# The join of a graph layer also normalises, turns and sums its rows, and the experts are picked in the same block

## The diff under test

The join takes over the normalising, turning and summing of its rows, in groups of five tiles (U = 5). Group statistics are made when a group's five tiles are joined, the rows are normalised into buffers of the join's own, transposes of a tile run eight tiles behind its products, and each turned group is summed by itself. The picking of experts is a stage of the same block; the requests for the matrices are issued in it as soon as the two numbers are written, both first matrices ahead of both second ones, with a semaphore for each first matrix. The second matrices land in the room of `g1_values`. Dummy matmuls: 12 instead of 22 before the last layer, 10 instead of 12 after the join. The whole is in one part, without the barrier after the join.

```diff
-def stage_join(c, s, tag, normed, raw, factors, bias, acc):
+def stage_join(c, s, tag, normed, raw, factors, bias, acc, mean, rstd, rows_t):
+    RING, GROUPS, KC = 3, T // U, D // 128
+    STATS, NORMAL, TURN, SUM = 2, U + 2, U + 3, 2 * U + 4
+    LAST = T + 2 * U
...
+        def norm_stats(g):
+            here = slice(g * U, (g + 1) * U)
+            dve.wait_ge(stats_done, (g + 1) * U)
+            link(V.tensor_tensor(dm[:, :], st[:, here, 1], st[:, here, 4], ALU.subtract))
+            link(V.tensor_tensor(mean[:, here], st[:, here, 1], st[:, here, 4], ALU.add))
+            link(V.tensor_scalar(mean[:, here], mean[:, here], 0.5, None, ALU.mult))
+            link(V.tensor_tensor(dm[:, :], dm[:, :], dm[:, :], ALU.mult))
+            link(V.tensor_tensor(var[:, :], st[:, here, 2], st[:, here, 5], ALU.add))
+            link(V.scalar_tensor_tensor(out=var[:, :], in0=dm[:, :], scalar=D / 4.0, in1=var[:, :], op0=ALU.mult, op1=ALU.add))
+            V.tensor_scalar(var[:, :], var[:, :], 1.0 / D, LN_EPS, ALU.mult, ALU.add).then_inc(var_ready, 1)
+            dve.wait_ge(std_ready, g + 1)
+            link(V.reciprocal(rstd[:, here], std[:, :]))
+
+        def normalise(t):
+            if t >= U:
+                dve.wait_ge(turned, t - U + 1)
+            V.tensor_scalar(rows[:, t % U, :], acc[:, t, :], mean[:, t:t + 1], rstd[:, t:t + 1],
+                            ALU.subtract, ALU.mult).then_inc(normal, 1)
+
+        def sum_up(g):
+            dve.wait_ge(kept, (g + 1) * U)
+            V.tensor_reduce(sums[:, :, g], rows_t[:, :, g * U * P:(g + 1) * U * P], AX.X, ALU.add).then_inc(summed, 1)
+
+        for t in range(LAST + 1):
+            if t < T:
+                dve.wait_ge(multiplied, t + 1)
+                if t >= RING:
+                    dve.wait_ge(added, t - RING + 1)
+                V.tensor_tensor(raw[:, t % RING, :], ps[t % RING], bias, ALU.add).then_inc(biased, 1)
+            if 0 < t <= T:
+                add(t - 1)
+            if STATS <= t < T + STATS:
+                take_stats(t - STATS)
+            g, k = divmod(t - NORMAL, U)
+            if 0 <= g < GROUPS:
+                if k == 0:
+                    for j in range(U):
+                        if j == 0:
+                            norm_stats(g)
+                        if j < 2 or t >= T:
+                            normalise(g * U + j)
+                elif t - k < T and k <= 3:
+                    normalise(g * U + k + 1)
+            g, k = divmod(t - SUM, U)
+            if k == 0 and 0 <= g < GROUPS:
+                sum_up(g)
+
+    @stage.scalar
+    def _(act):
...
+            act.wait_ge(turned, t + 1)
+            nc.scalar.copy(rows_t[:, :, t * P:(t + 1) * P],
+                           ps_t[t % RING].rearrange("p (j r) -> p j r", j=KC)).then_inc(kept, 1)
...
     @stage.tensor
     def _(pe):
+        def turn(t):
+            if t == 0:
+                pe.wait_ge(*normed.bank_done(len(BANKS_OF) - 1))
+            pe.wait_ge(normal, t + 1)
+            if t >= RING:
+                pe.wait_ge(kept, t - RING + 1)
+            for j in range(KC):
+                last = nc.tensor.transpose(ps_t[t % RING][:, j * P:(j + 1) * P], rows[:, t % U, j * 128:(j + 1) * 128],
+                                           c.ident[0:P, 0:P])
+            last.then_inc(turned, 1)
+
+        for t in range(T + TURN):
+            if t < T:
...
+            if t >= TURN:
+                turn(t - TURN)

-def stage_pick_experts(c, s, tag, rows_ready, rows_t, router, bias, picked, picked_w):
+def stage_pick_experts(c, s, tag, sums, summed, router, bias, picked, picked_w, loads):
+    @stage.sync
+    def _(sp):
+        sp.wait_ge(picked_made, 1)
+        loads.start(sp, picked)
...
-        dve.wait_ge(*rows_ready)
-        link(V.tensor_reduce(mean[:, :], rows_t[:, :, :], AX.X, ALU.add))
+        dve.wait_ge(*summed)
+        link(V.tensor_reduce(mean[:, :], sums[:, :, :], AX.X, ALU.add))
...
-        link(V.tensor_copy(picked[:, :], top_i[0:1, 0:TOPK]))
+        V.tensor_copy(picked[:, :], top_i[0:1, 0:TOPK]).then_inc(picked_made, 1)

+class PickedWeights:
+    def start(self, sp, picked):
+        experts = [sp.value_load(picked[0:1, k:k + 1], min_val=0, max_val=EXPERTS - 1) for k in range(TOPK)]
+        for k, e in enumerate(experts):
+            sp.dma_start(self.w1[:, k, :, :], w1[ds(e, 1)].rearrange("a p j h -> (a p) j h")).then_inc(self.w1_in[k], 16)
+            sp.dma_start(self.b1[:, k, :], b1[ds(e, 1)].rearrange("a p j -> (a p) j")).then_inc(self.w1_in[k], 16)
+        for k, e in enumerate(experts):
+            sp.dma_start(self.w2[:, k * FC:(k + 1) * FC, :], w2[ds(e, 1)].rearrange("a p j h -> (a p) j h")).then_inc(self.w2_in, 16)
+            sp.dma_start(self.b2[:, k, :], b2[ds(e, 1), :].broadcast_to([P, D])).then_inc(self.b2_in, 16)

 def stage_shared_ffn(...):
...
-        hold_clock(c, 7, 22)
-        pe.wait_ge(w1_in, 64)
+        hold_clock(c, 7, FILL_WEIGHTS)                  # FILL_WEIGHTS = 12
         rise(0, first=True)                             # now waits for w1_in[0], then w1_in[1]
         pe.wait_ge(w2_scaled, TOPK)
         repeat(pe, T // U, body, last=True)

 layer 1, list of stages of the join's block:
-            stage_norm_stats(c, s, "f1", c.x, mean, rstd, taken=joined.stats),
-            stage_hold_clock(c, None, 3, 12))
+        stage_hold_clock(c, None, 5, FILL_PICK),        # FILL_PICK = 10
+        stage_pick_experts(c, s, "f1b", joined.sums, joined.summed, param["f1_router"], param["f1_bias"],
+                           picked, picked_w, loads))
```

More of the change, by code:

```diff
@@ L29 @@
 BUCKETS = T * T
+FILL_WEIGHTS, FILL_PICK = 12, 10
 WINDOW = 2
@@ L1918, in stage_project_on @@
     return stage
-def stage_join(c, s, tag, normed, raw, factors, bias, acc):
+def stage_join(c, s, tag, normed, raw, factors, bias, acc, mean, rstd, rows_t):
     nc = c.nc
     stage = Stage()
-    RING = 3
-    st = s.enter_context(nc.sbuf_tensor(tag + "_st", [P, T, 6], F32))
-    ps = [c.banks[b][0:P, 0:D] for b in (7, 0, 1)]
-    multiplied, biased, added, stats_done = (
-        c.semaphore(f"{tag}_{n}") for n in ("multiplied", "biased", "added", "stats_done"))
-    stage.stats = (st, stats_done)
+    RING, GROUPS, KC = 3, T // U, D // 128
+    STATS, NORMAL, TURN, SUM = 2, U + 2, U + 3, 2 * U + 4
+    LAST = T + 2 * U
+    sb = lambda n, shape: s.enter_context(nc.sbuf_tensor(f"{tag}_{n}", shape, F32))
+    st, dm, var, std = sb("st", [P, T, 6]), sb("dm", [P, U]), sb("var", [P, U]), sb("std", [P, U])
+    sums = sb("sums", [128, KC, GROUPS])
+    ps = [c.banks[b][0:P, 0:D] for b in (7, 0, 1)]
+    ps_t = [c.banks[b][:, 0:KC * P] for b in (2, 3, 4)]
+    rows = raw[:, RING:RING + U, :]
+    multiplied, biased, added, stats_done, chain, var_ready, std_ready, normal, turned, kept, summed = (
+        c.semaphore(f"{tag}_{n}") for n in ("multiplied", "biased", "added", "stats_done", "chain", "var_ready", "std_ready",
+                                            "normal", "turned", "kept", "summed"))
+    stage.sums, stage.summed = sums, (summed, GROUPS)
     @stage.vector
@@ L1936, in _ @@
         V = nc.vector
+        link = linker(dve, chain)
         def add(t):
@@ L1945, in take_stats @@
             V.bn_stats(st[:, t, :], acc[:, t, :]).then_inc(stats_done, 1)
-        for t in range(T):
[L1948 to L1958, removed]
+        def norm_stats(g):
[10 more added lines that the diff above has]
+            link(V.reciprocal(rstd[:, here], std[:, :]))
@@ new lines, in _, with root @@
+    @stage.scalar
+    def _(act):
+        def root(g):
+            act.wait_ge(var_ready, g + 1)
+            nc.scalar.activation(std[:, :], var[:, :], ACT.Sqrt).then_inc(std_ready, 1)
+        root(0)
+        for t in range(T):
+            g, k = divmod(t, U)
+            if k == 3 and g + 1 < GROUPS:
+                root(g + 1)
+            act.wait_ge(turned, t + 1)
+            nc.scalar.copy(rows_t[:, :, t * P:(t + 1) * P],
+                           ps_t[t % RING].rearrange("p (j r) -> p j r", j=KC)).then_inc(kept, 1)
@@ L1960, in _ @@
     @stage.tensor
     def _(pe):
-        for t in range(T):
-            pe.wait_ge(*normed.bank_done(min(len(BANKS_OF) - 1, t // BANK_TILES + (1 if t >= 2 else 0))))
+        def turn(t):
+            if t == 0:
+                pe.wait_ge(*normed.bank_done(len(BANKS_OF) - 1))
+            pe.wait_ge(normal, t + 1)
             if t >= RING:
[L1965 to L1968, removed]
+                pe.wait_ge(kept, t - RING + 1)
[3 more added lines that the diff above has]
+            last.then_inc(turned, 1)
@@ new lines, in _ @@
+        for t in range(T + TURN):
+            if t < T:
+                pe.wait_ge(*normed.bank_done(min(len(BANKS_OF) - 1, t // BANK_TILES + (1 if t >= 2 else 0))))
+                if t >= RING:
+                    pe.wait_ge(biased, t - RING + 1)
+                for n, (left, right) in enumerate(factors):
```

(87 more changed lines are left out.)

## What the kernel has to compute

```python
cat = jnp.concatenate([x_norm, relu_1, relu_2], axis=1)      # 3125 x (256 + 128 + 64)
x = x + jax.nn.relu(cat @ Wfc + bfc)                          # the join: 3125 x 256
...
r = _layernorm(x, axis=-1)                                    # rows r go to the last layer
logits = jnp.mean(r, axis=0) @ Wr + br                        # one choice for all rows
w = softmax(logits); scale = jnp.where(w * N > capacity, capacity / (w * N), 1.0)
top_w, top_i = jax.lax.top_k(softmax(w * scale), 2); top_w = softmax(top_w)
y = sum(top_w[k] * (gelu(r @ W1[top_i[k]] + b1[top_i[k]]) @ W2[top_i[k]] + b2[top_i[k]]) for k in (0, 1))
return x + layer_norm(y + r, gamma, beta)
```

## Baseline

| what | value |
|---|---|
| time, median of 3 (lowest to highest) | 2002.96 us (2000.27 to 2004.45) |
| the profiled execution's own time, and its span | 2005.28 us, 2003.5 us |
| TensorE busy in the span | 1478.2 us (74%) |
| join, first and last products | 1698.4 and 1760.2 us |
| the two picked numbers written by VectorE | 1793.40 us, for 0.16 us |
| first expert matrix requested | 1797.05 us |
| first product of the last layer | 1807.52 us |
| granted TensorE clock, 1700 to 1712 us | 0.50 |
| the same, 1722 to 1762 us | 1.00 |
| the same, 1772 to 1790 us | 0.50 |
| the same, 1800 to 1808 and 1808 to 1820 us | 0.92 and 0.77 |

### Its profile

The page is one execution under the profiler, slowest core; times in us unless marked ns, Lnnn a source line. Parts: engine busy times, 40 slices in busy tenths (PEclk is TensorE's granted clock), DMA queues, the critical chain, the costliest instruction groups (busy, mean ns, idle before and its releaser), DMA issues. The chain is left out here.

```text
span 2003.5 us, 35600 instructions
## 1 busy us (share of the span) xinstructions
PE 1478.2 (74%) x9520; PEld 1145.9 (57%) x9527; DVE 1094.2 (55%) x2238; ACT 660.3 (33%) x1716; POOL 620.2 (31%) x639
## 2 busy tenths in 40 slices
PE   0155325777777777756799999998289989969997
PEld 0033213655555545525699999997255544638996
DVE  8999988888887998955311111111730211452455
ACT  3344411555555222202244444443020100024443
POOL 0143204777777777734122222221000000000000
PEclk9955656899999998965799999999699999869999
DMA  4000002555555455551788888884625173000000
GB/s 124 0 16 23 26 1 76 169 169 172 170 170 171 127 132 136 134 69 65 278 319 318 311 321 318 310 316 170 188 92 205 65 230 115 0 24 25 14 26 26
DMA packets 103482, 281.64 MB, mean 141 GB/s; under 512 B 46054, under 2 KB 60520, under 8 KB 88313
## 3 DMA queue, kind: packets, MB, share of 16 engines
q1 hardware_dynamic: 76842, 208.19, 29.7%
q0 software_dynamic: 26560, 72.49, 13.1%
HBM read 234.37 MB, written 46.24 MB: 140 GB/s over the span
## 5 line engine op out<-in xcount | busy, mean ns | idle before, releaser
L1080 POOL DMA_INDIRECT g0a_got<-support,g0a_idx x440 | 419.6, 954 | 174.8 <-issue 129.5
L1155 PE MATMUL psum<-g0a_got,g0a_hot 128*125 128x256 f32 x880 | 256.9, 422 | 110.7 <-DMA g0a_got<-support,g0a_idx 101.7
L1155 PEld LDWEIGHTS psum<-g0a_got,g0a_hot 128*125 128x125 f32 x880 | 156.0, 197 | 194.5 <-DMA g0a_got<-support,g0a_idx 135.3
L2297 ACT ACTIVATE f0e_hidden<-psum,f_bias 128x128 f32<-128x128 f32 x448 | 160.2, 368 | 188.9 <-PE psum L2319 162.3
L2319 PE MATMUL psum<-f0e_rows_t,f0e_weights 128*128 128x128 f32 x1792 | 215.2, 278 | 9.1 <-ACT f0e_hidden L2297 8.0
L2319 PEld LDWEIGHTS psum<-f0e_rows_t,f0e_weights 128*128 128x128 f32 x1792 | 212.7, 194 | 14.4 <-issue 10.8
L1067 ACT ACTIVATE g0a_hot<-g0a_match,g0a_by 128x125 f32<-128x125 bf16 x440 | 132.2, 385 | 219.8 <-DVE g0a_match L1099 214.0
L2332 PE MATMUL psum<-f0e_weights,f0e_hidden 128*128 128x256 f32 x896 | 202.7, 379 | 0.0
L1806 PE MATMUL psum<-g1s_blocks,g_split 125*128 125x500 f16 (+1 forms) x875 | 180.3, 357 | 5.9 <-DVE g_split L1538 5.4
L2332 PEld LDWEIGHTS psum<-f0e_weights,f0e_hidden 128*128 128x128 f32 x896 | 165.9, 190 | 20.2
L2268 DVE TENSOR_SCALAR f0e_rows_t<-psum,f_gain,f_shift 128x128 f32<-128x128 f32 x112 | 40.8, 406 | 207.6 <-PE psum L2306 207.6
(11 more groups left out here) (425 smaller groups left out, 2244.9 us busy)
## 6 DMA issues: line engine op xcount, KB each, us to landing
f0e_weights<-in_f_w SPq DMA_DIRECT2D x112, 1024.0 KB, 5.0
g1s_blocks<-counts SPq DMA_DIRECT2D x45, 800.0 KB, 4.2
counts<-g1n_blocks SPq DMA_DIRECT2D x25, 800.0 KB
g0a_got<-support,g0a_idx POOLq DMA_INDIRECT x440, 3.0
counts<-g1n_totals SPq DMA_DIRECT2D x196, 32.0 KB
f0e_weights<-backs SPq DMA_DIRECT2D x5, 1120.0 KB
x_now<-in_x SPq DMA_DIRECT2D x1, 3125.0 KB
support<-g_support SPq DMA_DIRECT2D x5, 625.0 KB
```

What stands on the lines that cost most here:

```text
L1080: nc.gpsimd.indirect_dma_start(out=got[:, h * H + k, :], out_offset=None, in_=values, in_offset=bass.IndirectOffsetOnAxis(ap=idx[:, h, k:k ...
L1155: mm = nc.tensor.matmul(ps[b], hot[:, k, :], got[:, k, :], start=(e == 0), stop=(e == 1))
L2297: nc.scalar.activation(hidden[:, h, :], ps_h[h % 4], ACT.Gelu, bias=bias1[:, ds(e * HC + h, 1)]).then_inc(gelu_done, 1)
```

## Measured

Change in run time: -0.65%.

The changed kernel takes 1989.92 us (median of 8 runs, 1986.07 to 1994.41) against 2002.68 us of the kernel before (8 runs, 1995.69 to 2007.61). The ratio is 0.9935, with a 95% interval of 0.992 to 0.995: 12.8 us less, where the interval allows 10 to 16. The profiled execution took 1989.82 us and spans 1988.1 us, 15.4 us less than that of before.

What follows compares the result with a forecast made beforehand. The prediction took one serial path to bound the kernel, with the join bound by TensorE. Its sum, 13 - 19 - 2 - 3 = -11 us, with two held back for VectorE's tight fit, gave 1994 us, 8 times in 10 between 1986 and 2001.

Steps and rivals of the forecast that it cites:

- What was to be removed behind the join: From the join's last bias addition to the long reduction's end: 28.2 us shrink to about 9.5, giving 19 us back.
- What was to be added in the join: Inside the join: transposes of 17 tiles 8 us, waits for VectorE 3.5, switching 1.5, together 13 us added.
- Two transposes: In the join, on TensorE: two transposes cost 0.45 us, at 0.22 per 125-column product; 8 us for 17 tiles.
- The four waits for VectorE: In the join, transposes in four groups wait for VectorE, 0.9 us each, adding 3.5 us.
- The 1.5 us for switching between products and transposes: In the join, TensorE's switching between products and transposes was estimated to add 1.5 us.
- The weights: From choice to first product: 12.3 us instead of 14, as the choice releases the requests directly; 2 us back.
- The clock at the last layer's start: Dummies run right up to the first products, so 64 take near 7.1 us at full clock, not 10.26; 3 us back.
- The rival: In the join, waits for VectorE drop the clock to 0.5; ten 4.0 us tiles cost 19 us: 2011 us; slower, 0.09.

## Afterwards

### Why the prediction was right

The prediction was 1994 us, within 1986 to 2001, with a chance of 0.78 for faster. Measured were 1989.92 us, 12.8 us less than before. The way and the main mechanism were right. Several terms had wrong sizes, one wait was not foreseen, and the saving of the weights' requests was looked for at the wrong mark.

**The main cause.** The time comes from doing the normalising, turning and summing of the rows while TensorE makes the join's products. With exactly this undone (all five groups moved behind the join, all else as changed) the kernel took 1998.55 us, 8.6 us more than the changed one's 1989.92; its stretch from the last bias addition to the mean went from 10.96 to 26.9 us, and its join from 68.1 to 60.5 us, 8.3 us net. This is two thirds of the 12.8 us. Most of the rest lies in how the experts' matrices come in. With their eight requests issued in the last layer's block and in the old order, and with one wait for both first matrices, all as before, the kernel took 1995.30 us, 5.4 us more than the changed one, though the intervals of their ratios still touch (0.9947 to 0.9976, and 0.992 to 0.995). What the missing barrier and the smaller numbers of dummies are worth, no run measured by itself. With the groups behind the join, and no barrier, the stretch from the last bias addition to the mean took 26.9 us against 28.24 in the kernel before, so there is little room for them.

**What was to be removed behind the join.** Forecast: 28.2 us shrink to 9.5, 19 us back. Measured: 28.24 to 10.96, 17.3 us back. The parts listed (2.1, 2.2, 2.0, 1 and 2.6) make 9.9 us, not 9.5. And the sum had two reductions behind the last bias addition, where there are three: the third group's, 1.45 us, stands in VectorE's order before the last tile's addition to `x_now`, so the last group's statistics chain began 4.1 us after the last bias addition and not 2.1. A reduction takes 1.45 us, not 1.33.

**What was to be added in the join.** Forecast: 13 us. The traces of before and after differ by 5.9 us; this is the term that was mis-sized most. At equal clock it is 7.6 us: the kernel with the groups behind the join has no transposes in it, had as many tiles at the low clock as the changed one, and its join took 60.5 us against 68.1.

- Two transposes were priced as two products of 125 columns, 0.45 us. They lengthen a tile from 2.11 to 2.28 us, so they cost 0.17. Of the 17 tiles counted, 16 stand ahead of the join's last product: 2.7 us, not 8. A row of products was the wrong row; it shows two records for a product, where a transpose shows one. The Trainium skill ("TensorE: Matmul & The Clock Gate", section "Terms") says that on trn2 the transpose mode is four times faster for FP32. The trace agrees in direction, not in size: 0.085 us for a transpose against 0.22 for an ordinary product of like size, a factor of 2.6.
- The four waits for VectorE were forecast at 0.9 us each, 3.5 in all. The terms given for one wait, 1.1 + 2.2 + 0.4 - 2.6, make 1.1, and TensorE sat idle for 1.37 us in the first wait and 1.10 in each of the other three. With the transposes of a tile run nine tiles behind its products instead of eight, the waits were gone, the join was 4.8 us shorter at equal clock (1.2 a wait) and the kernel took 1986.06 us. This step was right in its mechanism and a little small.
- The 1.5 us for switching between products and transposes rested on no row, and were not there: at full clock the weight load for the next product follows the transposes without an idle time.

**A wait that the prediction did not have.** Ten dummy matmuls, put there to keep TensorE's clock up, stand in TensorE's queue ahead of the router product. At the granted clock of 0.50, which TensorE had from 1772 to 1778 us, they outlast the mean: the router product came 1.88 us after it instead of 0.23. In the kernel whose only edit was the old order of the matrices' requests, which come later, the same dummies took 2.65 us and the delay was 0.24 us. So this cost was between nothing and 1.7 us, by when the clock came back.

**The weights.** Forecast: 12.3 us from the choice to the first product instead of 14, because the block ends only when all requests are issued. Measured: 10.2 instead of 14.1. That the block waits for the requests was right (the dummies begin 6.2 us after the choice, when the last request, at 1789.17 us, has been issued); the size was too cautious. But this is not where the early place pays, and this step of the prediction failed in its mechanism. With the same requests issued in the last layer's block TensorE started after 7.9 us, earlier than the changed kernel, and yet its first down product came 3.0 us later. The second matrices decide this: their scaling started 14.3 us after the choice instead of 12.2, and TensorE waited 3.00 us for it. Of the 3.0 us lost, 1.6 are a lower clock in that one trace: with the requests as late but in the old order the scaling was no earlier (14.4 us), TensorE waited 3.37 us for the second expert's first matrix instead, the clock was full from then on, and the loss was 1.4 us.

**The clock at the last layer's start.** Forecast: the first 64 records (32 products) take 7.1 us instead of 10.26, 3 us back. Measured: first up to first down product 7.92 instead of 10.09 us, 2.2 back. The clock was full from 1794 us, as forecast; ScalarE's table load, 1.28 us, then stops TensorE for 0.55 us.

**The rival.** It had the waits for VectorE pull the granted clock down to 0.5 within the join, for a kernel of 2011 us. The clock stayed at 1.00 from 1722 to 1762 us, and TensorE was idle for only 3.6 of these 40 us, in three waits.

The terms as measured are +5.9 - 17.3 + 1.65 - 3.9 - 2.2 = -15.8 us in this pair of traces. Of these 1.7 us are the luck of one tile fewer at the low clock, which leaves 14, near the 12.8 us of the medians. That the forecast was only 4 us off is partly luck as well: at equal clock the cost in the join was 5.4 us too high, and the saving behind it 1.7 too high and the delay of the router product 1.65 too low, which offset more than half of that.

### What to carry to other kernels

Work that only needs a tile's own rows can go into the loop of an engine-bound stage before it, if the other engine has room: here VectorE had 1.02 us idle in a tile of 2.12. What it costs is read from the longer tile and from the waits at group borders, and one more tile of distance between producer and consumer can remove those waits (4.8 us of the join at equal clock, 3.9 us of the median here). In a queue that runs in order, look at what the moved work now stands ahead of, as the third group's reduction did. When requests are moved, look at the last matrix that is needed, not the first: the first product came 2.3 us sooner with late requests, and the first down product 1.4 to 3.0 us later. A wait of its own for each matrix hides a late one (3.9 us where the second expert's first matrix was late, nothing where it was not). Dummy matmuls in an in-order queue must end before the work queued behind them becomes ready, at the low clock too.

### What the runs showed of the hardware

In the eight traces the join always begins at a granted clock of 0.50, with 4.0 us a tile. TensorE is busy without a gap meanwhile (14.0 of 14 us from 1700 to 1714 us, in the traces of before and after). In four of the traces the full clock came back after four such tiles, 15.9 to 16.0 us after the join's first product: in the changed kernel, in the one with the groups behind the join, in the one with the requests in the last layer's block and in the one with the requests in the old order. In four it came after five tiles, at 19.8 us: in the kernel before, in the one with both place and order of the requests undone, in the same with one wait for both first matrices, and in the one with the transposes nine tiles behind. The changed kernel and the one with place and order undone have the same join, yet their joins took 68.1 and 69.8 us. So 1.7 us of such a comparison belong to the moment at which the clock returns, and not to the change. The timeline of the kernel with the transposes nine tiles behind shows this moment, five slow tiles and then the first fast one:

```profile
1697.05 2.07 PE L2037 MATMUL psum<-wfc,g_turned 128*125 128x256 f32 x4 [3.02 <-ACT g_y L1870]
...
1713.03 2.07 PE L2037 MATMUL psum<-wfc,g_turned 128*125 128x256 f32 x4
1716.84 1.13 PE L2037 MATMUL psum<-wfc,g_turned 128*125 128x256 f32 x4
```

What makes it one or the other is open.
